# The products of the routing's one-hot packs move from VectorE to GpSimd

**Trace summary.** One profiled execution on the slowest core, in us unless ns is written; L12 is line 12 of the kernel. 1 busy time (PEld: TensorE's weight loads), 2 busy tenths in 40 slices (PEclk: granted clock), 3 DMA queues, 4 the chain that ended last, 5 costly groups with the idle time before them and its releaser, 6 DMA issues.

```text
span 1902.1 us, 29803 instructions
## 1 busy us (share of the span) xinstructions
PE 1808.4 (95%) x11068; PEld 1568.3 (82%) x11068; DVE 1279.3 (67%) x2890; ACT 1100.7 (58%) x2022; POOL 689.4 (36%) x507
## 2 busy tenths in 40 slices
PE   5999986699999999999999999999999999999997
PEld 3777765688888888888888888888888888888886
DVE  3799978786657665766576657665766576667551
ACT  3668667665555555555655565556555655565542
POOL 1101110425343533353435333533353435343333
PEclk8999987699999999999999999999999999999999
DMA  5364624525555555555555555555555555555544
GB/s 187 99 224 175 210 101 126 135 54 112 98 117 100 109 100 115 102 109 101 112 103 110 100 112 102 113 97 113 102 113 98 112 102 112 100 111 93 96 74 58
DMA packets 177777, 214.41 MB, mean 113 GB/s; under 512 B 20464, under 2 KB 102512, under 8 KB 176608
## 3 DMA queue, kind: packets, MB, share of 16 engines
q0 software_dynamic: 50176, 90.77, 31.4%
q1 hardware_dynamic: 127456, 121.74, 20.5%
HBM read 123.10 MB, written 89.34 MB: 112 GB/s over the span
## 4 chain that ended last, share of the span: by engine, by line
PE 85%; DVE 8%; ACT 3%; issue 2%; DMA 1%; SPq 1%; POOL 1%; POOLq 0%; DVEq 0%; ACTq 0%
PE PS L964 41%; PE PS L942 35%; PE PS L791 2%; PE PS L920 2%; PE PS L782 2%; DVE stats L1356 1%; PE PS L810 1%; DVE decay L1413 1%; PE PS L730 1%; DVE x_lo L1701 1%; DVE stats L1425 1%; DVE xn L1365 1%; DVE x_back L1468 1%; PE PS L744 1%; DVE heads L1463 1%
## 5 line engine op out<-in xcount | busy, mean ns | idle before, releaser
L644 POOL DMA_INDIRECT out_dram<-y_out,rows_now x288 | 484.0, 1681 | 813.0 <-ACT y_out L1272 734.8
L942 PE MATMUL PS<-x_hi,w_hi 128*128 128x270 f32 x1792 | 520.0, 290 | 6.2 <-DVE x_lo L1701 4.3
L942 PE MATMUL PS<-x_lo,w_hi 128*128 128x270 f32 x1792 | 516.5, 288 | 0.0
L942 PE MATMUL PS<-x_hi,w_lo 128*128 128x270 f32 x1792 | 516.2, 288 | 0.0
L964 PE MATMUL PS<-w_hi,h_hi 128*120 128x512 f32 x1152 | 458.0, 398 | 6.7 <-DVE h_lo L1708 6.7
L964 PE MATMUL PS<-w_lo,h_hi 128*120 128x512 f32 x1152 | 453.8, 394 | 0.0
L964 PE MATMUL PS<-w_hi,h_lo 128*120 128x512 f32 x1152 | 453.2, 393 | 0.0
L942 PEld LDWEIGHTS PS<-x_hi,w_hi 128*128 128x128 f32 x1792 | 339.3, 189 | 31.2 <-issue 4.6
L942 PEld LDWEIGHTS PS<-x_lo,w_hi 128*128 128x128 f32 x1792 | 340.2, 190 | 21.0
L942 PEld LDWEIGHTS PS<-x_hi,w_lo 128*128 128x128 f32 x1792 | 339.0, 189 | 0.0
L964 PEld LDWEIGHTS PS<-w_hi,h_lo 128*120 128x120 f32 x1152 | 208.9, 181 | 58.8
(11 more groups left out here) (194 smaller groups left out, 2283.2 us busy)
## 6 DMA issues: line engine op xcount, KB each, us to landing
w_raw<-in_L_ffn_W_dram SPq DMA_DIRECT2D x128, 256.0 KB, 4.0
w_raw<-in_L_ffn_W_dram SPq DMA_DIRECT2D x64, 512.0 KB, 4.5
x_front<-in_x_dram SPq DMA_DIRECT2D x8, 1024.0 KB, 7.0
vs<-in_ctx_dram SPq DMA_DIRECT2D x32, 256.0 KB, 4.9
maxima<-maxima_rows SPq DMA_DIRECT2D x8, 1024.0 KB, 4.6
x_back<-in_x_dram SPq DMA_DIRECT2D x8, 1024.0 KB, 8.8
out_dram<-x_back SPq DMA_DIRECT2D x8, 1024.0 KB, 6.8
xn_rows<-xn SPq DMA_DIRECT2D x8, 1024.0 KB, 7.5
```

Source lines behind the costliest of these rows:

```text
L644: G.indirect_dma_start(out=out[:, :], out_offset=bass.IndirectOffsetOnAxis(ap=rows_now[0:RT, u % HI:u % HI + 1], axis=0), in_=y_out[0:RT, ...
L942: ins = T.matmul(product_at(k, i), w[:, slot, a, kt * P:(kt + 1) * P], v[:, side, x, kt, :], start=(kt == 0 and n == 0), stop=(kt == 1 and ...
```

**Starting point.**

| | before |
|---|---|
| median of 3 runs | 1905.76 us (1905.68 to 1907.5) |
| span of the profiled execution | 1902.1 us |
| PE, DVE, ACT, POOL busy, whole span | 95%, 67%, 58%, 36% |
| products of one-hot and value (L1545) on DVE | 16, mean 458 ns, 7.3 us in all |
| DVE busy in 287 to 303 us, in 303 to 325 us | 12.29 of 16.00 us, 19.96 of 22.00 us |
| granted clock in 287 to 303, 339 to 344, 344 to 353 us | 1.00, 0.54, 0.50 |
| PE on packs 14 and 15 (16 matmuls from 348.39 us) | 3.66 us |
| slot list made, first gather on POOL | 353.21 us, 353.75 us |

**Computes.**

```python
h   = _layernorm(x1)                     # 4096 tokens
lg  = h @ Wg.T                           # router logits, 8 experts
top = two largest of softmax(lg)         # each token chooses two experts
# a choice's rank within its expert gives it one of the expert's slots,
# choices beyond the capacity (1075) are dropped
# slot -> token: the list of rows that each expert gathers
out = x1 + tanh(g_ffn) * (expert outputs, weighted, added at their tokens)
```

**Modification.** For packs 0 to 13 the comparison stays on VectorE, and the product by the token's value is done by GpSimd in place. A semaphore tells GpSimd that a pack has been marked; GpSimd's product signals TensorE. GpSimd does packs 0 and 1 behind the mask of the last batch's second head, packs 2 and 3 behind that of its fourth head, and packs 4 to 13 when all masks are done. Packs 14 and 15 stay on VectorE and signal TensorE with a semaphore of their own.

```diff
+        FIRST_LATE = GROUPS[1][1] * NQ // (B * PACK)      # 14
@@ GpSimd
+            def values(first, end):
+
+                for g in range(first, end):
+                    pool.wait_ge(high_marked, g + 1)
+                    mine = one_hi[:, g % RING, :, :]
+                    value = rb[:, 6, PACK * g:PACK * (g + 1)].rearrange("p (i o) -> p i o", o=1).to_broadcast([P, PACK, E * HI])
+                    G.tensor_tensor(mine, mine, value, ALU.mult).then_inc(high_made, 1)
+
             def slot(b):
                 if there(b):
                     for h in range(NH):
                         mask(b, h)
+                        if b == B - 1 and h % 2 == 1:
+                            values(h - 1, h + 1)

             for b in range(0, B):
                 slot(b)
+            values(NH, FIRST_LATE)
@@ TensorE, tables(first, end)
-                    pe.wait_ge(high_made, g + 1)
+                    if g < FIRST_LATE:
+                        pe.wait_ge(high_made, g + 1)
+                    else:
+                        pe.wait_ge(late_high_made, g - FIRST_LATE + 1)
@@ VectorE, highs(first, end, chain)
-                    chain(V.tensor_tensor(mine, each, where, ALU.is_equal))
-                    V.tensor_tensor(mine, mine, value, ALU.mult).then_inc(high_made, 1)
+                    if g < FIRST_LATE:
+                        V.tensor_tensor(mine, each, where, ALU.is_equal).then_inc(high_marked, 1)
+                    else:
+                        chain(V.tensor_tensor(mine, each, where, ALU.is_equal))
+                        V.tensor_tensor(mine, mine, value, ALU.mult).then_inc(late_high_made, 1)
```

More of the change, by code:

```diff
@@ L268, in build @@
         last_low_made = sem("last_low_made")
+        late_high_made = sem("late_high_made")
+        high_marked = sem("high_marked")
         halves_normed = sem("halves_normed")
```

**After the run.** The kernel needs nearly the same time, 0.47% more.

| | before | after |
|---|---|---|
| median | 1905.72 us of 4 runs (1904.32 to 1907.5) | 1914.42 us of 4 runs (1912.89 to 1916.86) |
| ratio, 95% interval | | 1.0047 (1.0035 to 1.006) |
| profiled execution: time, span | span 1902.1 us | 1916.86 us, span 1914.8 us |
| DVE busy, whole span | 1279.3 us | 1276.4 us |
| POOL busy, whole span | 689.4 us | 698.9 us |

The kernel is slower by 8.7 us, 0.47% by the ratio. The profiled execution of after is the longest of its four, and the two spans differ by 12.7 us. Part of that has nothing to do with the change: the mask of the last batch's first head starts at 270.29 us against 267.69 us, although nothing is changed up to there, and in a second profile of the same changed kernel it starts at 265.13 us.

What follows compares the result with a forecast made beforehand. The prediction took the path through TensorE's wait for GpSimd's products behind the last mask, then VectorE's weighing, normalisations and choice: 1905.8 + 3.9, less at most some tenths, gives 1909.6 us, range 1907.6 to 1911.8.

Steps and rivals of the forecast that it cites:

- The saving on VectorE: First fourteen products: VectorE loses about 6.4 us of work, hardly any on the path; savings only lengthen its waits for TensorE.
- Where the new wait sits: TensorE's tables of packs 2 and 3, ahead of the last scores: their products can't start before 298.5, behind the last mask.
- When it ends: Products of packs 2 and 3 end near 299.3 and 300.2; TensorE then takes 0.3 us to start.
- the sum: Times chained from GpSimd's last mask: products from 298.5, first ending near 299.3, scores near 301.4, weighing's end near 304.5.
- The range estimated for a GpSimd product: GpSimd's product of 288 elements: 0.5 to 1.2 us, estimated from its 0.67 us for 512 elements.
- The step that failed: Last scores and weighing: 0.87 us for a pack, then weighing's end about 3.1 us after the scores start, near 304.5.
- the forecast's own sum: VectorE's weighing ends near 304.5 instead of 300.64, a shift of 3.9 us, with normalisations and choice behind it.
- The clock as a way back: Last two packs, 3.66 us at a granted 0.50: moved into full clock, they return 1.8 us or more; time 1907.8 or less.
- No later wait absorbs the shift: Normalisations and choice up to 324 us, nearly all VectorE's own work: no wait could absorb 3.9 us; table, gathers, experts follow.

**Why the forecast was right about the wait and wrong about the time.**

The main cause is the place of two small products in GpSimd's program. The products of packs 2 and 3 stand behind the last head's mask there, while TensorE wants them ahead of the last head's scores. TensorE stops for 4.67 us, and during that stop its granted clock falls from 1.00 (2.4 GHz) to 0.50 (1.2 GHz). Counted from the start of that mask, the fourth, VectorE's next normalisations come 6.63 us later than before: 3.9 us for the wait and 2.8 us for the low clock behind it. With the same two products put behind the third head's mask, and all fourteen still on GpSimd, the kernel took 1905.97 us against 1905.6 us for the kernel before and 1913.5 us for the changed one. With all products left on VectorE and only a wait for the fourth mask put ahead of the same tables, the kernel took 1909.7 us and those normalisations came 5.79 us later.

**The saving on VectorE was forecast as worthless: right.** The forecast said that VectorE only waits longer for TensorE's ranks. The kernel with packs 2 and 3 behind the third mask keeps all fourteen products off VectorE and is not measurably faster or slower (ratio 1.0006, 0.9997 to 1.0015); its waits for the ranks are 2.50 and 1.43 us, where they were 0.35 and 1.31 us.

**Where the new wait sits: right. When it ends: right by luck.** The forecast put the first product's end 1.5 us and the tables' start 1.8 us after the start of the fourth mask; the tables started 1.80 us after it. But that product took 1.09 us, not the 0.8 us of the sum, and ended 1.74 us after the mask's start; and TensorE started 0.06 us behind it, not 0.3 us. The two misses cancel. The range estimated for a GpSimd product, 0.5 to 1.2 us, held: 0.66 to 1.10 us.

**The step that failed: 0.87 us for the table of a pack and 3.1 us from the scores' start to the end of VectorE's weighing, both taken from rows at full clock.** The forecast carried the durations of an uninterrupted TensorE over to a TensorE that had just stood still for 4.67 us. The scores then started 5.28 us after the mask, not the 3.6 us forecast, and the normalisations, directly behind the weighing, 9.36 us after it, not 6.7 us. In the changed kernel the granted clock is 0.63 over the 8 us from the tables on, where the kernel before had 1.00; the tables took 3.69 us instead of 1.90 and the scores 3.47 us instead of 2.37. With the wait filled by products of zeros the clock stayed at 1.00, the tables took 2.00 us, the scores 2.37 us, and the normalisations started 6.61 us after the mask. That is the forecast's own sum: 3.88 us later than before, where 3.9 us had been forecast. So the term that was missing is the low clock after the wait, 2.8 us in this stage; the whole kernel fell from 1913.5 to 1908.53 us when the wait was filled, against a forecast of 1909.6 us. Of those 5.0 us this stage shows 2.8, and the rest is not explained.

The Trainium skill, in "TensorE: Matmul & The Clock Gate", section "What's actually happening", says that the throttled state is the default one and that activity releases it, between 1.2 and 2.4 GHz. The trace agrees: the tables took 3.69 us after an idle 4.67 us, and again after an idle 3.62 us, and 2.00 us when the time was worked through.

**The clock as a way back: wrong way round.** The forecast named TensorE's clock only as the thing that might return 1.8 us at the end of the routing. The last two packs took 3.66 us before and after alike, so nothing came back there. Ahead of the second ranks packs 10 and 11 took 1.08 and 1.61 us instead of 3.78 us together, with a granted clock of 0.96 (344 to 353 us) instead of 0.54 (339 to 344 us); the 0.34 us given back between the first ranks and the slot list go with that, but no run tests it.

**No later wait absorbs the shift: right.** The slot list came 7.65 us later, counted from the mask, and the experts follow it: from there to the end the two profiles of the changed kernel take 2.5 and 1.9 us more than before, and the kernel with packs 2 and 3 behind the third mask 1.8 us more without being measurably slower, so this remainder is not shown to be the change's. 1.35 of the 7.65 us arise between the choice of experts and the ranks, where TensorE ran at a granted 0.50 (334 to 342 us) against 0.65 over the same step before (325 to 331 us): the clock rose 5.4 us behind the choice before (at 329.2 us) and 9.0 us behind it after (at 342.0 us). Why it rose later is open. The kernel with packs 2 and 3 behind the third mask shows 1.11 us of it, without the wait; the kernel with the wait filled shows all of it, without the low clock behind the wait; and the kernel with the wait alone shows all of it, without a product on GpSimd. So it is put down to none of the three. The 7.65 us of the trace and the 8.7 us of the medians agree within the interval of the ratio, 6.7 to 11.4 us.

**The range ended at 1911.8 us**, because it allowed for no loss at the clock; the time was 1914.42 us. Of the 4.8 us between forecast and median, 2.8 us are the low clock behind the wait, 1.0 us is the open step at the ranks less what came back behind it, and 1.0 us is the difference between medians and trace.

**What to carry to other kernels.**

Before moving an operation to a less busy engine, write down what stands ahead of it in that engine's program and what the consumer does behind it: here 1.7 us of work cost about 8 us because it came after a mask that was made later than its consumer's turn. Price a new wait of TensorE twice: the idle time, and the matmuls behind it should the granted clock fall to half, as it did here in waits of 4.67 and of 3.62 us. Where the products could go between two masks instead of behind the last one, that order cost nothing measurable.

**What the runs showed of the hardware beyond that.**

GpSimd and VectorE slowed each other where their operations on two inputs overlapped. VectorE's comparison of a pack took 453 ns on average before and 584 ns after. A product of 128 x 16 elements, which took 0.17 us before, took 0.60 us while GpSimd's first two products ran; in the timeline of DVE after, 278 to 290 us:

```profile
283.18 0.34 DVE L1366 SCALAR_TENSOR_TENSOR small<-small 128x16 f32<-128x16 f32 x1 [2.64 <-ACT small L1043]
283.56 0.60 DVE L1367 TENSOR_TENSOR small<-small 128x16 f32<-128x16 f32 x1
284.20 0.59 DVE L1368 SCALAR_TENSOR_TENSOR small<-small 128x16 f32<-128x16 f32 x1
284.82 0.18 DVE L1470 TENSOR_TENSOR small<-small 128x16 f32<-128x16 f32 x1
```

GpSimd's two products ran from 283.47 to 284.14 and from 284.10 to 284.76 us, and the two slow operations of VectorE ended 0.02 and 0.03 us behind them, at 284.16 and 284.79 us: each lasted until the product beside it had ended. The other way round, the product of pack 2, which began while VectorE was in a sum of 128 x 512 elements (L1485, 300.50 to 301.62 us), took 1.09 us, where the next one took 0.66.

The slowing is one reason why VectorE's busy time fell by 2.9 us and not by the 6.4 us of the fourteen products (14 x 458 ns): the fourteen longer comparisons alone give back 1.8 us (14 x 131 ns). The Trainium skill, in "GPSIMD Engine Reference", section "8. Key points", says that GpSimd shares its SBUF interfaces with VectorE and contends with its instructions of two SBUF inputs; the trace agrees, with 0.60 us for 0.17. The same section puts VectorE at about twice GpSimd's speed for elementwise work; here it was 667 ns at the median against 458 ns, a factor of 1.46 at 288 elements, and the measurement decides.
